# Causal mask of an attention layer: from TensorE matmuls on the scores to GpSimd selects on the exponentials

**Profile.** One profiled execution on the slowest core, in us unless ns is written; L12 is line 12 of the kernel. 1 busy time (PEld: TensorE's weight loads), 2 busy tenths in 40 slices (PEclk: granted clock), 3 DMA queues, 4 the chain that ended last, 5 costly groups with the idle time before them and its releaser, 6 DMA issues.

```text
span 3568.4 us, 57747 instructions
## 1 busy us (share of the span) xinstructions
PE 3037.4 (85%) x18772; PEld 1663.1 (47%) x18772; DVE 1439.5 (40%) x5208; ACT 1592.6 (45%) x2211; POOL 953.3 (27%) x721
## 2 busy tenths in 40 slices
PE   8999995579898888888888989797979898989984
PEld 5655663334444444445454545353535353535433
DVE  4666664323334343424242424242424242424222
ACT  2333321145455545555554545454545454545550
POOL 3333332223131313131313131313131322222200
PEclk9999998689999999999999999898989898989996
DMA  2111122043232324242424242424232424242320
GB/s 75 59 59 59 59 62 76 12 91 81 58 94 57 98 53 106 50 107 53 107 47 105 46 105 48 103 49 102 52 99 52 104 49 102 52 99 53 88 64 15
DMA packets 165980, 254.49 MB, mean 71 GB/s; under 512 B 18368, under 2 KB 140352, under 8 KB 153408
## 3 DMA queue, kind: packets, MB, share of 16 engines
q1 hardware_dynamic: 165696, 250.71, 28.5%
HBM read 156.27 MB, written 84.93 MB: 68 GB/s over the span
## 4 chain that ended last, share of the span: by engine, by line
PE 27%; issue 25%; POOL 10%; DMA 8%; DVE 4%; ACT 4%; SPq 3%; DVEq 1%; POOLq 0%; ACTq 0%
PE s_o_bank L1168 8%; PE s_s_tile L1145 6%; DMA s_x<-x_mix 5%; PE s_post_bank L1130 3%; POOL s_rest L1292 3%; DMA s_den<-s_odd_num 3%; PE s_prep_bank L1122 2%; POOL s_turned_qk L1286 2%; POOL s_x L1278 2%; ACT s_probs L1240 2%; POOL s_turned_qk L1287 2%; PE s_prep_bank L1091 2%; SPq L980 2%; PE s_s_tile L1150 1%; ACT s_part L1226 1%
## 5 line engine op out<-in xcount | busy, mean ns | idle before, releaser
L1240 ACT ACTIVATE s_probs<-s_s_tile 128x1024 f32<-128x1024 f32 (+3 forms) x1536 | 1161.0, 810 | 1026.9 <-PE s_s_tile L1150 894.1
L1145 PE MATMUL s_s_tile<-s_q_rows,s_k_rows 96*128 96x512 bf16 (+3 forms) x3072 | 786.9, 342 | 155.7 <-issue 88.6
L1168 PE MATMUL s_o_bank<-s_probs,s_v 128*32 128x512 f32 (+3 forms) x6144 | 686.0, 519 | 0.1
L1145 PEld LDWEIGHTS s_s_tile<-s_q_rows,s_k_rows 96*128 96x128 bf16 x3072 | 275.1, 100 | 865.6 <-issue 424.0
L1150 PE MATMUL s_s_tile<-s_identb,s_mask 128*128 128x128 bf16 x2048 | 408.8, 227 | 0.0
L185 POOL TENSOR_TENSOR s_prep_var_eps<-s_prep_moments,c_eps 128x4 f32<-128x4 f32 x64 | 14.9, 233 | 933.0 <-DVE s_prep_moments L179 933.0
L1116 PE MATMUL s_prep_bank<-s_prep_xnT,s_w_qk 128*128 128x512 f32 x512 | 251.4, 614 | 14.7 <-DVE s_rope L1432 13.6
L380 ACT ACTIVATE t_silu<-t_psG,t_b_ig 128x512 f32<-128x512 f32 x128 | 88.0, 687 | 376.2 <-PE t_psG L311 376.2
L338 PE MATMUL t_psY<-t_w_so,t_silu 128*128 128x256 f32 x1024 | 237.7, 392 | 0.0
L1168 PEld LDWEIGHTS s_o_bank<-s_probs,s_v 128*32 128x32 f32 x6144 | 122.8, 110 | 231.0 <-issue 208.0
L1084 PE MATMUL s_prep_bank<-c_ident,s_prep_xn 128*128 128x128 f32 x512 | 90.1, 305 | 164.2 <-DVE s_prep_xn L192 161.5
(11 more groups left out here) (160 smaller groups left out, 4010.9 us busy)
## 6 DMA issues: line engine op xcount, KB each, us to landing
parts<-s_part SPq DMA_DIRECT2D x192, 256.0 KB, 2.2
s_q_rows<-parts SPq DMA_DIRECT2D x128, 256.0 KB, 4.4
s_k_rows<-parts SPq DMA_DIRECT2D x64, 384.0 KB, 6.9
t_x<-x SPq DMA_DIRECT2D x32, 512.0 KB, 4.4
x_mix<-t_x_out SPq DMA_DIRECT2D x32, 512.0 KB, 3.2
s_x<-x_mix SPq DMA_DIRECT2D x16, 1024.0 KB, 9.8
s_q_rows<-parts SPq DMA_DIRECT2D x128, 128.0 KB, 3.4
s_k_rows<-parts SPq DMA_DIRECT2D x64, 256.0 KB, 7.7
```

Source lines behind the costliest of these rows:

```text
L1145: last = pe.matmul(s_tile[p][:, j, off:QC], k_rows[:, hg % 2, h, kb * P:(kb + 1) * P], q_rows[:, hg % 2, h, qc * QC + off:(qc + 1) * QC], ...
L1168: last = pe.matmul(o_bank[n % 2][32 * h:32 * h + 32, off:QC], v[:, col:col + 32], probs[:, s % 2, h, off:QC], start=(kb == 0), stop=(kb >= ...
L1240: act.activation(probs[:, s % 2, 2 * p:2 * p + 2, off:QC], s_tile[p][:, :, off:QC], ACT.Exp, scale=float(HD) ** -0.5).then_inc(exped[p], 1)
```

**Old kernel.**

| what | before |
|---|---|
| time, median of 3 runs | 3557.73 us (3554.38 to 3561.27) |
| profiled execution: its time, its span | 3570.17 us, 3568.4 us |
| TensorE busy | 3037.4 us (85%) |
| ScalarE busy | 1592.6 us (45%) |
| VectorE busy | 1439.5 us (40%) |
| GpSimd busy | 953.3 us (27%) |
| mean granted TensorE clock | 0.925 of full speed |
| weight loads of scores (L1145) waiting for exponentials, stretch 1125 to 2500 us | 153.5 us |
| transposes (L1084) waiting for normalised rows, same stretch | 70.5 us, 8 times, the longest 10.0 us |

**Reference program.**

```python
x = x + 0.5 * _L1_ffn_ref(_layernorm(x), ...)
x = x + _L1_attn_ref(_layernorm(x), Wq, Wk, Wv, Wo)
x = x + 0.5 * _L1_ffn_ref(_layernorm(x), ...)
...
scores = jnp.einsum('bhqd,bhkd->bhqk', q, k) * scale
causal = jnp.tril(jnp.ones((Sv, Sv), dtype=bool))
scores = jnp.where(causal[None, None], scores, -jnp.inf)
attn = jax.nn.softmax(scores, axis=-1)
out = jnp.einsum('bhqk,bhkd->bhqd', attn, v)
```

**Modification.** The mask is no longer added to the scores by a matmul with an identity. GpSimd sets the part of the exponentials above the diagonal to zero instead (`cut`), in one select over the four heads of a diagonal step. The product with V of a step is issued one step later, with three buffers of exponentials in place of two. The addition of half the bias, which was one GpSimd operation per half of a sequence's work, comes in four pieces.

```diff
-    8: [("turn", 2)], 9: [("turn", 3)], 10: [("zg", 0)], 11: [("zg", 1), ("bias", 0)], 12: [("zg", 2)],
-    13: [("zg", 3)], 14: [("route", 0)], ...
+    8: [("turn", 2)], 9: [("turn", 3)], 10: [("zg", 0)], 11: [("zg", 1), ("bias", 0)], 12: [("zg", 2), ("bias", 1)],
+    13: [("zg", 3), ("bias", 2)], 14: [("route", 0), ("bias", 3)], ...
...
+PROBS = 3
-COPY_AT = {min(e + 1, TAIL): n for n, e in enumerate(SLOT_END)}
+COPY_AT = {min(e + 2, TAIL): n for n, e in enumerate(SLOT_END)}
+DIAGONAL = [_s for _s, (_hg, _qc, _kb) in enumerate(SLOT_OF) if _kb >= KQ * _qc]
...
-    probs = m.sb("probs", [P, 2, HG, QC])
+    probs = m.sb("probs", [P, PROBS, HG, QC])
...
         def score(b, s):
...
-                    if kb >= KQ * qc:
-
-                        last = pe.matmul(s_tile[p][:, j, off:off + P], mask[:], identb[:],
-                                         start=False, stop=True, skip_group_check=True)
...
         def weigh_v(b, s):
...
-            for p in range(2):
-                pe.wait_ge(exped[p], b * STEPS + s + 2)
+            if kb >= KQ * qc:
+                pe.wait_ge(masked, b * NDIAG + DIAGONAL.index(s) + 1)
+            else:
+                for p in range(2):
+                    pe.wait_ge(exped[p], b * STEPS + s + 2)
...
             for s in range(STEPS + 1):
                 if b is not None and s + 1 < STEPS:
                     score(b, s + 1)
+                if b is not None and s == STEPS:
+                    weigh_v(b, s - 1)
...
-                if b is not None and s < STEPS:
-                    weigh_v(b, s)
+                if b is not None and 0 < s < STEPS:
+                    weigh_v(b, s - 1)
...
-                pool.wait_ge(side.xn_ready, b * side.norms + 2)
-                pool.tensor_tensor(at(x, b % 3), at(x, b % 3), row_bcast(half_b[:], TS, [P, TS, D]),
-                                   ALU.add).then_inc(side.biased, 1)
+                if k == 0:
+                    pool.wait_ge(side.xn_ready, b * side.norms + 2)
+                rows = at(x, b % 3)[:, 2 * k:2 * k + 2, :]
+                pool.tensor_tensor(rows, rows, row_bcast(half_b[:], 2, [P, 2, D]), ALU.add).then_inc(side.biased, 1)
...
+        def cut(b, s):
+
+            hg, qc, kb = SLOT_OF[s]
+            off = (kb - KQ * qc) * P
+            for p in range(2):
+                pool.wait_ge(exped[p], b * STEPS + s + 2)
+            pool.sem_inc(cut_waited, 1)
+            block_of = probs[:, s % PROBS, :, off:off + P]
+            pool.affine_select(out=block_of, in_=block_of, compare_op=ALU.is_ge, fill=0.0, base=0,
+                               pattern=[[0, HG], [1, P]], channel_multiplier=-1).then_inc(masked, 1)
+
         def iteration(b, p, q):
             for s in range(STEPS + 1):
+                if b is not None and s in DIAGONAL:
+                    cut(b, s)
                 if p is not None:
                     for kind, k in PREP.get(s, ()):
                         side_item(prep, bank_a, kind, k, p)
```

More of the change, by code:

```diff
@@ L685 @@
     2: [("stats", 0)], 3: [("stats", 1), ("norm", 0)], 4: [("turn", 0)], 5: [("turn", 1)], 6: [("norm", 1)],
-    8: [("turn", 2)], 9: [("turn", 3)], 10: [("zg", 0)], 11: [("zg", 1), ("bias", 0)], 12: [("zg", 2)],
-    13: [("zg", 3)], 14: [("route", 0)], 15: [("tally", 0)], 16: [("gate_exp", 0)], 17: [("weigh", 0)], 18: [("zturn", 0)],
+    8: [("turn", 2)], 9: [("turn", 3)], 10: [("zg", 0)], 11: [("zg", 1), ("bias", 0)], 12: [("zg", 2), ("bias", 1)],
+    13: [("zg", 3), ("bias", 2)], 14: [("route", 0), ("bias", 3)], 15: [("tally", 0)], 16: [("gate_exp", 0)], 17: [("weigh", 0)], 18: [("zturn", 0)],
     19: [("zturn", 1)], 20: [("y", 0)], 21: [("y", 1)], 22: [("y", 2), ("stats", 2)], 23: [("y", 3), ("norm", 2)],
@@ L698 @@
     15: [("turn", 0)], 16: [("turn", 1)], 17: [("norm", 1)], 19: [("turn", 2)], 20: [("turn", 3)], 21: [("bias", 0)],
-    22: [("zg", 0)], 23: [("zg", 1)], 25: [("zg", 2)], 26: [("zg", 3)], 27: [("route", 0)], 29: [("gate_exp", 0)],
+    22: [("zg", 0), ("bias", 1)], 23: [("zg", 1), ("bias", 2)], 25: [("zg", 2), ("bias", 3)], 26: [("zg", 3)], 27: [("route", 0)], 29: [("gate_exp", 0)],
     30: [("weigh", 0)], 33: [("zturn", 0)], 34: [("zturn", 1)], 35: [("y", 0)], 36: [("y", 1)], 38: [("y", 2)],
@@ L710 @@
 HGSTEPS = STEPS // NHG
-COPY_AT = {min(e + 1, TAIL): n for n, e in enumerate(SLOT_END)}
-HALF = {SLOT_END[NSLOTS // 2 - 1] + 4: ("recip", 0), SLOT_END[NSLOTS // 2 - 1] + 8: ("scale", 0)}
+PROBS = 3
+COPY_AT = {min(e + 2, TAIL): n for n, e in enumerate(SLOT_END)}
+HALF = {SLOT_END[NSLOTS // 2 - 1] + 5: ("recip", 0), SLOT_END[NSLOTS // 2 - 1] + 9: ("scale", 0)}
+DIAGONAL = [_s for _s, (_hg, _qc, _kb) in enumerate(SLOT_OF) if _kb >= KQ * _qc]
+NDIAG = len(DIAGONAL)
 DEN = QC // 4
@@ L868, in sequence_programs @@
     cos, sin = m.sb("cos", [P, S]), m.sb("sin", [P, S])
-    identb, mask = m.sb("identb", [P, P], BF16), m.sb("mask", [P, P], BF16)
     q_rows, k_rows = m.sb("q_rows", [n_rows, 2, HG, S], BF16), m.sb("k_rows", [n_rows, 2, HG, S], BF16)
@@ L920, in sequence_programs @@
     exped = [m.sem(f"exped{p}") for p in range(2)]
-    used, copied = m.sem("used"), m.sem("copied")
+    used, copied, masked, cut_waited = m.sem("used"), m.sem("copied"), m.sem("masked"), m.sem("cut_waited")
     checked, rotated = m.sem("checked"), m.sem("rotated")
@@ L974, in rows @@
             if not (isinstance(b, int) and b == 0 and hg < 2):
-                sp.wait_ge(used, b * STEPS + HGSTEPS * (hg - 1) + 2)
+                sp.wait_ge(used, b * STEPS + HGSTEPS * (hg - 1) + PROBS)
             span = slice(hg * HG * S, (hg + 1) * HG * S)
@@ L1168, in weigh_v @@
                 last = pe.matmul(o_bank[n % 2][32 * h:32 * h + 32, off:QC], v[:, col:col + 32],
-                                 probs[:, s % 2, h, off:QC], start=(kb == 0), stop=(kb >= KQ * qc),
+                                 probs[:, s % PROBS, h, off:QC], start=(kb == 0), stop=(kb >= KQ * qc),
                                  skip_group_check=True)
@@ L1192, in tensor @@
             pe.wait_ge(ones_ready, 1)
-        pe.sem_inc(used, 2)
+        pe.sem_inc(used, PROBS)
         sequences(pe, iteration, bank_a, bank_b)
@@ L1239, in exps @@
                 act.wait_ge(scored[p], b * STEPS + s + 1)
-                act.activation(probs[:, s % 2, 2 * p:2 * p + 2, off:QC], s_tile[p][:, :, off:QC], ACT.Exp,
+                act.activation(probs[:, s % PROBS, 2 * p:2 * p + 2, off:QC], s_tile[p][:, :, off:QC], ACT.Exp,
                                scale=float(HD) ** -0.5).then_inc(exped[p], 1)
@@ L1314, in iteration @@
                             check_range(q)
-        pool.memset(identb[:], 0.0)
-        pool.memset(mask[:], 0.0)
         pool.memset(seen[:], 0.0)
@@ L1320, in gpsimd @@
         pool.iota(iota[:], pattern=[[1, NT]], base=0, channel_multiplier=0, allow_small_or_imprecise_dtypes=True)
[L1321 to L1326, removed]
         pool.drain()
@@ L1415, in side_item @@
                 if kind == "y":
-                    dve.wait_ge(side.biased, b + 1)
+                    dve.wait_ge(side.biased, b * 4 + k + 1)
                 dve.wait_ge(side.full, n)
@@ L1436, in side_item @@
                 if not isinstance(b, int) or b > 0:
-                    dve.wait_ge(used, (b - 1) * STEPS + STEPS - TS + 2 * k + 4)
+                    dve.wait_ge(used, (b - 1) * STEPS + STEPS - TS + 2 * k + 2 + PROBS)
                 for t in range(2):
@@ L1447, in copy_sums @@
             hg, qc = n // NQC, n % NQC
-            dve.wait_ge(used, b * STEPS + SLOT_END[n] + 3)
+            dve.wait_ge(used, b * STEPS + SLOT_END[n] + 1 + PROBS)
             if hg % 2 == 0:
```

**Forecast.** The prediction took TensorE, busy 85% of the span, to set the pace where the change acts. From 3558 us it took 74 for masks and added 8 for selects: about 3492 us, 8 times in 10 between 3445 and 3540.

**After the run.** Slower: a run takes 0.53% more time than it did.

The kernel became slower: 3579.12 us (median of 5 runs, 3576.28 to 3582.86) against 3561.27 us for the kernel before beside it, a ratio of 1.0053 with a 95% interval of 1.0039 to 1.0068.

What follows compares the result with a forecast made beforehand.

Steps and rivals of the forecast that it cites:

- the price of a mask: In diagonal steps on TensorE, a mask and the next score start 0.06 us apart, so a step loses 0.23 us.
- I leave 20 of 32 steps: Of a sequence's 32 diagonal steps, 20 were counted as gaining 0.23 us each, 74 us over 16 sequences.
- most selects hide: GpSimd's selects, estimated at 0.9 us each, mostly fit the step of about 3.6 us ahead of a product.
- The strongest way to slower: Selects delay GpSimd's splits, last low part and rows: 10 us a sequence, 150 us, giving 3634 us; slower had chance 0.08.
- the splits of q and k: Where GpSimd splits q and k, eight selects fall, mostly into its waits for ScalarE: 0.5 us a sequence, 8 us.

**Why the prediction was wrong.**

The forecast was 3492 us and faster with a chance of 0.87; the kernel took 3579 us, 0.5% more than before. Runs with single parts of the change lead from the kernel before to the changed one, in shares of 3562 us: leaving out the mask matmuls gains 1.27%, 45 us; the product with V one step later, with its third buffer of exponentials, then costs 0.78%, 28 us; the bias in pieces, nothing that can be measured; the selects 1.07%, 38 us. These shares add up to the measured 0.53% by construction, since each is the difference of two neighbouring kernels; in another order they could differ. The prediction had 74 us of gain, nothing for the later product, and 8 us for the selects. About 30 of the 87 us between forecast and measurement lie in each of the three.

**The main cause.** All three went wrong in one stretch above all: steps 13 to 20 of the 48 steps of a sequence, in which VectorE does the routing of the next sequence and TensorE then waits for the result, z. What ends this stretch is VectorE's chain, not TensorE's work. It took 18.4 us in the kernel before, 19.3 with the masks left out, 20.0 with the product also one step later, and 20.9 in the changed kernel: 2.4 us a sequence, 39 us in 16 sequences, where the prediction expected a gain. In the first three the chain takes the same 10.2 us, and only TensorE's idle time ahead of z grows: 1.60, 2.15 and 2.95 us. Behind it the clock falls: the product takes 1.94 us at 1.2 GHz in place of 1.06 at 2.4 GHz, in 3 of 14 sequences before and in all 14 of each of the other two.

The selects then make the chain itself longer, 11.4 us. They and the pieces of the bias hold up VectorE: GpSimd's queue, with selects in it, comes to the last piece of the bias when VectorE begins the routing, and VectorE's first subtraction then takes 1.0 us on average in place of 0.2. Without the selects, with the same pieces in the same steps, it takes 0.2 us. In the changed kernel TensorE idles 1.4 us of this time at a select in step 15 and 2.6 us ahead of z; with the selects on a tile that nobody waits for it idles 4.1 us ahead of z, and the kernel is no faster. With all selects in place and only the bias pieces of the next sequence one step earlier, off the routing, the chain took 10.5 us, the stretch 19.1, and the kernel 3555.7 us, 27 us less than the changed kernel by the ratios (0.9976 and 1.0053) and under the kernel before. So the place of the bias pieces decided between slower and faster. The collision is not 27 of the 38 us of the selects, however: the idle time ahead of z was 1.70 us in that kernel and the clock held in 10 of 14 sequences, whereas without any select it is 2.95 us and the clock fell in all 14. Against the kernel without selects, the selects cost 0.9 us a sequence in this stretch, 15 us in all, and 0.7 us a sequence, 11 us, in steps 32 to 44, where GpSimd splits q and k; where the rest of the 38 us went was not traced to a cause.

With the idle time ahead of z filled by spare transposes, the clock held in the changed kernel and steps 13 to 20 took 19.7 us in place of 20.9, so that the fall is due to the idle time; that gain was lost again in another stretch, and the whole was 3574 us, not clearly different from 3579. The Trainium skill (TensorE: Matmul & The Clock Gate, What's actually happening) has the lower clock, 1.2 GHz, as the state of an idle TensorE. The trace agrees: behind the 2.64 us of idle time it is at 1.2 GHz in 12 of 14 sequences, and with that time filled it is not in any.

**Right: the price of a mask, and that it pays only where TensorE sets the pace.** A diagonal step in such a stretch became 0.2 to 0.3 us shorter with the masks left out (step 22: 4.10 to 3.81 us), where 0.23 us had been reckoned. Around the change of sequence the eight diagonal steps 44 to 47 and 0 to 3, counted as no gain, became 2.2 us shorter together with the masks left out, but step 5, in which TensorE waits for the first normalised rows of the x load, became 1.7 us longer.

**Mis-sized: "I leave 20 of 32 steps", 74 us.** Twenty diagonal steps in each sequence were taken to be paced by TensorE and to gain 0.23 us each. Without masks and without anything in their place the kernel gained 44 us. The step count took steps 13 to 20 as paced by TensorE but for those without side work. VectorE's chain paces them; without masks TensorE merely came there sooner, idled 2.15 us in place of 1.60, and the clock fell in every sequence, so that the stretch became 0.8 us longer where some 0.7 us were to be gained. Times 16 that is 24 of the 30 us missing. That it is the clock which makes it longer is argued from the kernel with the idle time filled; without masks alone that was not tried.

**Left out: the later product, taken as free.** It costs 28 us. Before, the product of step 17 stood ahead of the transposes of z in TensorE's order and filled time in which TensorE waits anyway; now it stands behind them, and the idle time grew from 2.15 to 2.95 us. The period of a sequence grew by 1.8 us (172.4 to 174.2). Steps 13 to 20 grew by 0.7 us, steps 0 to 5 by 0.8, where the time at the low clock rose from 6.2 to 8.7 us, and steps 20 to 47 by 1.2 in many small differences; steps 5 to 13 became 0.9 us shorter. Why these moved, outside steps 13 to 20, was not tried.

**Right in its words and wrong in its conclusion: "most selects hide".** With the selects on a tile that nobody waits for, the kernel took 3584.9 us, no less than with them on the path, so TensorE's wait for them is indeed free. The step that failed is to judge the selects by their own latency and by GpSimd's idle share of 73%, and not to ask which other engine's instructions they hold up. The strongest way to slower that was named, the selects ahead of the low parts delaying the rows by 150 us, did not happen: all selects together cost 38 us, and from the last low part to the next scores the changed kernel takes 17.3 us where the kernel before takes 18.4. For the splits of q and k 0.5 us a sequence was counted, and 0.7 us was found.

**What to carry to other kernels.**

Before work is moved to an idle GpSimd, look at which VectorE instructions with two SBUF inputs or on long fp32 rows will run beside it, and at whether a chain of them sets the end of a stretch; moving four additions of 1.3 us by one step each was worth 27 us here. In a stretch that another engine's chain ends, work taken from TensorE is not a gain but idle time, and idle time can lower its clock for what comes next: look at the idle time ahead of the wait and the granted clock behind it, before and after. When a product is put off by a step, look for the waits that it used to fill.

**What the runs showed of the hardware.**

- TensorE's idle time ahead of the transposes was followed by a granted clock of 1.2 GHz in all 14 sequences looked at where it was 2.15, 2.95 or 4.11 us, in 12 of 14 where it was 2.64 us, in 4 where it was 1.70, in 3 where it was 1.60 and in none where it was 0.46 us.
- GpSimd's select of 128x512 float32 took 646 ns, its addition of the same size 1275 ns. A VectorE tensor_tensor of 128x64, 205 ns alone, took 1012 ns on average; beside that addition, in 14 of 16 sequences, it took about 1105 ns and ended 0.08 us after it. VectorE's tensor_scalar of 128x256, 407 ns alone, took 711 ns beside a select and 1386 ns beside a select and an addition.
- The stretch at 1.2 GHz after the wait for the x load took one of two lengths, 10.2 or 13.7 us, and in sequences 1 to 13 of the kernel before the period was 176.9 us with the longer one (6 sequences) and 174.7 us with the shorter (7); two of the six also fell to the low clock behind z, and without them it is 176.4. That the one causes the other was not tested, but a gain elsewhere can be hidden by such a shift.
